# A decay scaling moved from TensorE to VectorE, a later set of grams, and unread products in a wait of the local attention

## The diff under test

Log beta is no longer added on TensorE. VectorE multiplies each bank of exponentials by beta (`scale_rows`), two banks ahead of the first product with the grams and two between the steps of the substitution. The grams of tiles 4 to 7 are issued behind two banks of decays instead of ahead of all; VectorE waits for all eight tiles of grams before it reads any. In the local attention TensorE multiplies the identity by a 512-column buffer four times before it turns the first queries and keys and once after; nothing reads these products.

```diff
@@ delta_stage, TensorE
-                for h in range(2):
+                def gram_half(h):
                     pe.wait_ge(keys_ready, 3 * h + 3)
                     for t in range(4 * h, 4 * h + 4):
                         grams(...)
+                gram_half(0)
 
-                def masked_decays(bank, sums, mask, terms, logs=None):
+                def masked_decays(bank, sums, mask, terms):
                     nc.tensor.matmul(o, sums, terms, start=True, stop=False)
-                    if logs is not None:
-                        nc.tensor.matmul(o.rearrange("p (t h) c -> p t h c", t=2), m.ident[:],
-                                         bcast(logs.unsqueeze(3), P, 2, H1, C1), start=False, stop=False)
                     return nc.tensor.matmul(o, m.identb, bcast(mask...), start=False, stop=True)
...
                 for q in range(4):
                     pe.wait_ge(cut_ready, q + 1)
+                    if q == 2:
+                        gram_half(1)
...
-                    masked_decays(..., m.logs[:, 2 * q:2 * q + 2, H1:2 * H1]).then_inc(decays_done, 1)
+                    masked_decays(...).then_inc(decays_done, 1)
@@ delta_stage, ScalarE, ahead of the two copies to m.rs
+                act.wait_ge(keys_ready, 6)
@@ delta_stage, VectorE
+                def scale_rows(q):
+                    dve.wait_ge(exp_ready, q + 1)
+                    n = slice(2 * q * H1, (2 * q + 2) * H1)
+                    nc.vector.tensor_tensor(m.ek[:, n, :], m.ek[:, n, :], bcast(m.beta[:, n].unsqueeze(2), P, 2 * H1, C1),
+                                            ALU.mult).then_inc(rows_scaled, 1)
+
                 def grams_by_decay(h, g):
-                    dve.wait_ge(gram_done, 4 * h + 4)
-                    dve.wait_ge(exp_ready, 2 * h + 2)
+                    dve.wait_ge(gram_done, NT)
+                    dve.wait_ge(rows_scaled, 2 * h + 2)
...
+                scale_rows(0)
+                scale_rows(1)
                 for g in range(4):
                     grams_by_decay(0, g)
                 gather_systems(0)
                 for j in range(1, HC - 1):
                     half_step(j)
-                    if j in (2, 3, 4, 5):
-                        grams_by_decay(1, j - 2)
+                    if j in (1, 2):
+                        scale_rows(j + 1)
+                    if j in (3, 4, 5, 6):
+                        grams_by_decay(1, j - 3)
@@ window_stage, TensorE
+                def keep_busy(n):
+                    for _ in range(n):
+                        nc.tensor.matmul(m.ps[:, SB, :], m.ident[:], m.hT[:, 0:HALF], start=True, stop=True)
...
                 pe.wait_ge(ctx_kT, 1)
+                keep_busy(4)
                 turn_qk(0)
+                keep_busy(1)
                 pe.wait_ge(padded, 2)
                 first_scores(0)
```

More of the change, by code:

```diff
@@ L953, in delta_stage @@
                      "decay_ready beta_ready small_done small_ready sums_done sums_ready sd_done sd_ready cut_ready "
-                     "decays_done exp_ready gram_done n_ready own_gram own_exp at_ready keys_turned w_ready kd_ready "
+                     "decays_done exp_ready rows_scaled gram_done n_ready own_gram own_exp at_ready keys_turned w_ready kd_ready "
                      "bed_ready rkd_ready wvj_ready bf_ready v_done vs_ready vb_ready gate_ready rk_turned rk_ready "
@@ L961, in delta_stage @@
             decay_ready, beta_ready, small_done, small_ready, sums_done, sums_ready, sd_done, sd_ready, cut_ready,
-            decays_done, exp_ready, gram_done, n_ready, own_gram, own_exp, at_ready, keys_turned, w_ready, kd_ready,
+            decays_done, exp_ready, rows_scaled, gram_done, n_ready, own_gram, own_exp, at_ready, keys_turned, w_ready, kd_ready,
             bed_ready, rkd_ready, wvj_ready, bf_ready, v_done, vs_ready, vb_ready, gate_ready, rk_turned, rk_ready,
@@ L1056, in _ @@
                         pe.wait_ge(exp_ready, 1)
-                    masked_decays(DB[q], m.upto[:], m.maskb[:, 0, :], m.bp[:, 2 * q * H1:(2 * q + 2) * H1, :],
-                                  m.logs[:, 2 * q:2 * q + 2, H1:2 * H1]).then_inc(decays_done, 1)
+                    masked_decays(DB[q], m.upto[:], m.maskb[:, 0, :], m.bp[:, 2 * q * H1:(2 * q + 2) * H1, :]).then_inc(decays_done, 1)
                 pe.wait_ge(cut_ready, 5)
```

## The program it belongs to

```python
# the delta rule: per head and chunk, the matrix that is inverted
diff = decay[..., :, None] - decay[..., None, :]
L_mask = jnp.where(tril, jnp.exp(jnp.where(tril, diff, 0.0)), 0.0)
A_strict = jnp.where(strict_lower, -(jnp.einsum('bhnck,bhndk->bhncd', wk_beta, wk) * L_mask), 0.0)
Tmat = jsp.solve_triangular(eye - A_strict, jnp.broadcast_to(eye, A_strict.shape), lower=True)
v = Tmat @ v
wk_cumdecay = Tmat @ (wk_beta * decay_exp)
...
# the local attention, twice
q, k, v = jnp.split(shift_token(x) @ wqkv, 3, axis=-1)      # then split into 8 heads of 64
q, k = rotary_xpos(l2norm(q) * qs, l2norm(k) * ksc)
o = local_attention(q, k, v)                                # window 64, softmax
x = x + o @ wo
```

## Where the time went without the edit

| what | value |
|---|---|
| time, median of 3 runs | 861.99 us (858.54 to 864.87) |
| the profiled execution's own time | 859.91 us |
| its span, slowest core | 858.1 us (cores 849.0 to 858.1) |
| TensorE busy | 686.8 us (80% of the span) |
| VectorE busy | 518.0 us (60%) |
| ScalarE busy | 424.5 us (49%) |
| GpSimd busy | 88.7 us (10%) |
| granted clock, 567 to 572 us, 572 to 576, 576 to 584 | 0.50, 0.51, 1.00 |
| granted clock, 676 to 692 us, 692 to 700, 700 to 722 | 0.71, 0.50, 0.79 |
| granted clock, 770 to 790 us, 790 to 800 | 0.68, 0.95 |

### Its profile

One profiled execution on the slowest core, in us unless ns is written; L12 is line 12 of the kernel. 1 busy time (PEld: TensorE's weight loads), 2 busy tenths in 40 slices (PEclk: granted clock), 3 DMA queues, 4 the chain that ended last, 5 costly groups with the idle time before them and its releaser, 6 DMA issues. The chain is left out here.

```text
span 858.1 us, 15898 instructions; the slowest of 8 cores (849.0 to 858.1 us)
## 1 busy us (share of the span) xinstructions
PE 686.8 (80%) x5744; PEld 447.6 (52%) x5744; DVE 518.0 (60%) x1753; ACT 424.5 (49%) x1001; POOL 88.7 (10%) x80
## 2 busy tenths in 40 slices
PE   4958777866479999999999998677699678857885
PEld 2422222213346666666666665256688447734773
DVE  3638999997985655546565562359853346335542
ACT  1029999995236655656656563142100244433542
POOL 1300000004730000000000000000000133103220
PEclk9977777867579999999999999859655578877885
DMA  3100000000000000000000000020000100020000
GB/s 89 46 25 13 13 26 13 25 0 10 1 1 10 2 10 2 10 3 10 11 1 11 1 2 2 0 81 2 4 3 2 30 0 1 1 94 16 1 1 6
DMA packets 11485, 12.40 MB, mean 14 GB/s; under 512 B 3976, under 2 KB 8848, under 8 KB 11408
## 3 DMA queue, kind: packets, MB, share of 16 engines
q1 hardware_dynamic: 11408, 11.39, 4.7%
HBM read 11.25 MB, written 0.13 MB: 13 GB/s over the span
## 5 line engine op out<-in xcount | busy, mean ns | idle before, releaser
L850 ACT ACTIVATE prob<-prob,nmax 128x256 f32<-128x256 f32 (+7 forms) x128 | 98.8, 772 | 93.6 <-DVE nmax L762 93.6
L284 ACT ACTIVATE yT<-pen,cand 128x1024 bf16<-128x1024 f32 (+1 forms) x124 | 114.2, 923 | 0.6
L762 DVE CUSTOM_DVE_ANT_0 prob<-ps,pen 128x256 f32<-128x256 f32 (+7 forms) x128 | 91.2, 753 | 33.4 <-PE ps L666 32.6
L686 PE MATMUL ps<-ident,prob 128*128 128x128 f32 x576 | 84.1, 285 | 16.0 <-ACT pT L862 16.0
L666 PE MATMUL ps<-kT,qT 64*128 64x512 f32 (+3 forms) x384 | 82.6, 544 | 8.8 <-DVE nmax L762 8.5
L702 PE MATMUL ps<-pT,v 128*64 128x128 f32 x1152 | 79.3, 283 | 12.6 <-DVE pT L774 11.4
L702 PEld LDWEIGHTS ps<-pT,v 128*64 128x64 f32 x1152 | 63.6, 140 | 46.8 <-ACT pT L862 25.3
L686 PEld LDWEIGHTS ps<-ident,prob 128*128 128x128 f32 x576 | 62.9, 143 | 37.1 <-ACT pT L862 21.7
L774 DVE COPY pT<-ps 128x128 f32<-128x128 f32 (+3 forms) x96 | 46.9, 489 | 52.1 <-PE ps L686 51.5
L310 DVE TENSOR_SCALAR_CACHE_REDUCE yT<-pen,cand 128x640 bf16<-128x640 f32 (+2 forms) x93 | 62.5, 697 | 0.4
L862 ACT ACTIVATE pT<-ps 128x512 f32<-128x512 f32 (+2 forms) x96 | 51.6, 537 | 6.2 <-PE ps L686 5.5
(11 more groups left out here) (352 smaller groups left out, 1318.8 us busy)
## 6 DMA issues: line engine op xcount, KB each, us to landing
pack<-in_packs SPq DMA_DIRECT2D x9, 256.0 KB, 2.5
wst<-in_qkv_packs SPq DMA_DIRECT2D x8, 192.0 KB, 2.3
wqkv<-in_wqkv SPq DMA_DIRECT2D x2, 768.0 KB, 5.4
srelu<-in_rope SPq DMA_DIRECT2D x2, 512.0 KB, 3.7
w<-in_w SPq DMA_DIRECT2D x2, 341.0 KB, 3.1
xp<-in_x SPq DMA_DIRECT2D x1, 512.0 KB, 4.2
wprojT<-in_wprojT SPq DMA_DIRECT2D x1, 512.0 KB
wo<-in_wo SPq DMA_DIRECT2D x2, 256.0 KB, 6.8
```

The lines of the kernel that those rows point to most:

```text
L284: nc.scalar.activation(m.junk[:, joff(t):joff(t) + P * (t + 1)], m.pen[:, t, 0:P * (t + 1)], ACT.Sign, bias=m.candf[:, i:i + 1], scale=-1. ...
L686: ins = nc.tensor.transpose(m.ps[:, GB[g % 3], (k - k0) * P:(k - k0 + 1) * P], m.prob[:, u % 4, k * P:(k + 1) * P], m.ident[:])
L762: nc.vector.tensor_tensor_reduce(m.prob[:, u % 4, 0:w], m.psf[:, score_bank(t, h) * HALF:score_bank(t, h) * HALF + w], m.pen[:, t, 0:w], 1 ...
L850: nc.scalar.activation(m.prob[:, u % 4, 0:w], m.prob[:, u % 4, 0:w], ACT.Exp, bias=m.nmax[:, u % 4:u % 4 + 1], scale=-1.0, accum_out=m.esu ...
```

## On the chip

Faster: a run takes 1.2% less time than it did.

| | before | after |
|---|---|---|
| time, median | 863.43 us (4 runs, 858.54 to 865.75) | 853.60 us (4 runs, 851.03 to 855.10) |
| ratio | | 0.988, 95% interval 0.984 to 0.9919 |
| the profiled execution's own time | 859.91 us | 853.55 us |
| its span, slowest core | 858.1 us | 851.8 us |
| spans of its eight cores, mean | 854.2 us | 847.9 us |

The change makes the kernel 1.2% faster, 10.4 us by the ratio (7.0 to 13.8). On another chip the same kernel took 852.94 us, ratio 0.9909 (0.9866 to 0.9951). In some executions the cores of one die run at a lower clock; all ratios here, and all medians in the experiments, leave those out.

What follows compares the result with a forecast made beforehand. The prediction took the kernel to be bound by chains between engines where the change acts. Delta rule 0.3 us plus local attention 4 us (both layers) made 4.3 us gained: 857.7 us, 8 times in 10 between 852 and 862.

Steps and rivals of the forecast that it cites:

- The sum is 4.3 us gained: Whole kernel: 0.3 us from the delta rule plus 4 us from both local attention layers, giving 857.7 us.
- Four unread products cost 4.1 us and end about when GpSimd delivers: Local attention, TensorE's wait before the turn: about 4 x 1.02 us if the clock is still high, ending at 693.9.
- 2 us in each layer: Local attention with the clock kept up: turns and copies 0.45 us sooner, first scores 0.5 us less, later work another 1 us.
- That the clock is lost in the long wait before the turn: Local attention: TensorE idles 4.81 us for GpSimd, then runs at the lower clock; a projection takes 1.91 us, not 1.02.
- about 0.3 us gained: Delta rule: grams' multiplication starts near 577.7 instead of 579.26, 1.5 us gained; two scalings in VectorE's chain cost 1.25 us.
- The clock has already fallen when the unread products start: Rival, local attention: each unread product takes about 2 us, delaying the turns 4 us per layer; about 870 us, no chance of its own.

Runs made afterwards that it cites:

- second comparison: The changed kernel measured again, unaltered, against the kernel before on another chip: 852.94 us (10 runs), ratio 0.9909 (0.9866 to 0.9951).

## Afterwards

### Why the prediction was right in its direction and low in its size

The main cause of the measured outcome: the unread products shorten the time that TensorE spends at its lower clock in the two local attentions, from 22 us in each to 11.5 and 14.1 us, and the two stages take 3.9 and 2.0 us less on the mean of the cores. With these products alone in the kernel before, a core's mean span fell by 6.3 us; with the delta rule's part alone by 0.3 us, which is noise (single runs' means differ by up to 4 us). The clock is the link in three ways: on the slowest core a projection behind the wait takes 1.02 us instead of 1.91; a single product that leaves the long wait empty but shortens the low clock gives 4 to 8 us too; and among cores of one and the same kernel each us less at the low clock goes with 0.29 us less of the stage.

- **"The sum is 4.3 us gained."** Measured were 10.4 us on the slowest core (7.0 to 13.8) in the first comparison and 7.8 us (4.2 to 11.5) in a second one, and 6.2 us on the mean of the cores in the profile. The direction was right and the measured 853.6 us lay inside the range of 852 to 862, near its lower end; the likeliest value, 857.7 us, was 4 us too high. Beyond 1%, which got a chance of only 0.13, is where the first comparison ended (1.2%); the second gave 0.9%. The sum was worked out on one core's chain and is best held against the mean of the cores: 4.3 forecast, 6.2 in the profile and 7.4 in the second comparison. The rest of the miss lies between the cores: the slowest gains more than the mean, because the cores' spread is smaller too. In the second comparison 861.8 us is 7.2 above the mean core before, 852.9 us is 5.7 above it after. Why the spread shrinks was not tried.
- **Four unread products cost 4.1 us and end about when GpSimd delivers.** Right in the main. At full clock they took 3.70 us and TensorE waited another 0.55 to 0.76 us; on the four cores that stood at 0.81 in the first layer they took 4.49 us and the turn followed without a wait, starting about 0.3 us later in the stage than on the others. It was then done within 1.67 us instead of 2.02.
- **"2 us in each layer."** This is the term that was too small: 3.9 us in the first layer, 2.0 in the second. The reasoning stopped at the first tile, and there it was nearly right: the first tile's last masked scores come 2.4 us sooner in each layer. The later tiles gave another 1.5 us in the first layer and took back 0.4 in the second, so that the 2.0 us measured there hit the forecast partly by luck, and the stages around them gave 0.9 us. The sum should have counted all the time at the low clock in a stage (22 of 58 us), not the first stretch alone: over 128 local attentions each us of it goes with 0.29 us of the stage's length.
- **That the clock is lost in the long wait before the turn.** Half the story. One product behind the turn, with the 4.8 us wait left empty, took 6.2 us off a core's mean span (4.4 and 7.9 in its two runs), about as much as four products in the wait (6.5). It can't hold the clock, which has fallen by then, but it closes the gap of 1.24 us between the turn and the first scores, and the low clock lasts some 3 to 7 us there instead of 7 to 10 (eight cores, both layers). The Trainium skill ("TensorE: Matmul & The Clock Gate", Part 1) describes the low state as the default that activity releases; the trace agrees: in the kernel before the clock falls from 1.00 to 0.50 late in the wait or as it ends, and is back at 1.00 after those 7 to 10 us of work.
- **Delta rule, "about 0.3 us gained"** (1.5 us by an earlier first product of grams and decays, less 1.25 us for two scalings in VectorE's chain)**.** Measured: 0.5 us lost in one profile and 0.1 in another, so nothing. That this is close to the forecast is luck: it left out a longer wait and a catch-up behind it, which nearly cancel. The first product of grams and decays came 1.74 us sooner (forecast 1.5). The two scalings between the steps of the substitution took 0.69 us each (forecast 0.62). The forecast didn't see that TensorE, done sooner with its decays, waits longer for VectorE: 3.94 us instead of 1.77 on the mean. Its clock falls in that wait on every core, so the first half of the values' products took 6.35 us instead of 4.87. VectorE waited 3.50 us instead of 0.82 for a copy on ScalarE, which stands behind the activation of these values in ScalarE's list. So VectorE began the second half of the inverses 2.2 us later in the stage than before; it made up 1.7 us of this by the stage's end. With TensorE's wait filled by three unread products the first half took 5.33 us and VectorE's wait fell to 1.89 us (6.27 and 3.42 in the profile beside it without them), which shows the clock as the cause of these two; the stage as a whole ended 0.4 us sooner, which is within the noise.
- **"The clock has already fallen when the unread products start", 870 us.** Four products of 2 us each would then have delayed the turn. It did not happen: in all 16 local attentions of the profile the stretch with the products shows 1.00 or 0.81 throughout.

Open is what sets the 1.5 us of the later tiles: two profiles of the same kernel differ there by 0.8 us. In them the low stretch that begins some 25 us into the first local attention is missing on two cores and on one.

### What to carry to other kernels

Where TensorE works at its lower clock behind a wait, add up all such stretches of the stage before pricing a cure, and look at the small gaps behind the wait as well as at the wait: a single unread product in a gap of 1.2 us brought 4 to 8 us, about as much as four in the wait of 4.8. Unread products delay nothing while they end before the wait does, so their number is read from the wait's length and from the time of one product at the clock that holds there; one that overruns a little (0.26 us here) can still pay. An operation that leaves TensorE's path can lengthen its next wait and cost the clock there; follow the time to the end of the stage before counting it as gained.

### What the runs showed of the hardware

A third level of the clock appears, 0.81 of full speed, beside 0.50 and 1.00; a 512-column product then takes 1.23 us for its two records (1.02 at full clock, 1.9 to 2.0 at half). The Trainium skill ("TensorE: Matmul & The Clock Gate", Part 1) names it as a current limit that takes a whole die to 13/16 when three of its cores run dense matmuls. The 13/16 agrees with the 0.81; that it takes a whole die holds in some profiles and not in others. In the second profile of the changed kernel, the stretch from 574 to 577 us on cores 5, 6 and 7 of one die:

```profile
core 5: us, PE busy (x) PEld busy (x) DVE busy (x) ACT busy (x) POOL busy (x), PEclk, DMA share, GB/s
574.00:577.00 3.00, 3.00 (x31) 1.90 (x29) 2.77 (x7) 1.26 (x3) 0.00 (x0) 1.00 0.00 0
core 6: us, PE busy (x) PEld busy (x) DVE busy (x) ACT busy (x) POOL busy (x), PEclk, DMA share, GB/s
574.00:577.00 3.00, 3.00 (x8) 1.11 (x6) 2.80 (x6) 1.20 (x2) 0.00 (x0) 0.81 0.00 0
core 7: us, PE busy (x) PEld busy (x) DVE busy (x) ACT busy (x) POOL busy (x), PEclk, DMA share, GB/s
574.00:577.00 3.00, 3.00 (x8) 1.11 (x6) 2.83 (x6) 1.19 (x2) 0.00 (x0) 0.81 0.00 0
```

Core 4 shows 1.00 like core 5, with as busy a TensorE, so here the level goes by pairs of cores. In the first profile of the changed kernel all four cores of that die stood at 0.81 in the delta rule. In every profile the cores at 0.81 make up whole pairs (0 and 1, 2 and 3, 4 and 5, 6 and 7).

The level is not tied to the new delta rule. In that stage none of the eight cores of the kernel before stood at 0.81, four did in each profile of the changed kernel, two with the delta rule's part alone, and six with the filled wait; but with the old delta rule and one unread product behind the turn, cores 2 and 3 stood there too, for 31 and 27 us. In each of these profiles the same cores had already stood at 0.81 once, from 533 to 537 us on, ahead of all that the change touches. In the kernel before, cores 4 to 7 did so from 536 to 538 us on and didn't stand there again in the delta rule. What brings it on stays open.
